# Two transformer layers on one core: phase by phase, against attention in 256 slots with dense units in them

## The chip, the cores and the metric

The program runs on one core of one Trainium2 chip. The time is the device time of one execution, in microseconds. Before the change three executions took 1404.53, 1398.54 and 1398.48 us, so the median is 1398.54 us.

## What is computed

The input x is (4, 512, 512) in float32: four batches of 512 tokens with 512 features. Two layers follow, each with attention and a dense part, with a layer norm ahead of each:

```python
x = x + attn0(layernorm(x))   # 32 heads of 16, full attention, biases on q, k, v and output
x = x + ffn0(layernorm(x))    # one 512x512 product, weights from scales and 5-bit codes, bias
x = x + attn1(layernorm(x))   # 32 heads of 16, causal, rotation of q and k by position
x = x + ffn1(layernorm(x))    # three 512x512 products of +-1 weights, relu between them
```

In attn1 the rotation takes neighbouring features as pairs; all pairs have one frequency, so cos and sin depend on the position alone. The softmax subtracts the row's maximum.

## The kernel before, in words

Everything is float32 in and out. TensorE has no fast product of float32, so operands are split. A dense product uses two parts of type fp32r and three passes (`three_pass`, lines 105 to 107: high by high, low by high, high by low). The score product splits q and k in three bf16 parts and stacks six pairs of them along the contraction: 96 rows for a head of 16, 99 with the rows that subtract the maximum.

The program is a chain of six phases, each over all four batches, with the engines' queues written out by hand inside each:

1. `pre_phase` (layer 0): layer norm, transposes by TensorE, q, k and v of each token tile of 128 (12 products of 512 columns for each), q and k transposed back, split in three parts and stored in DRAM (`qk_parts`, line 228).
2. `attention_phase` (layer 0): 16 groups of 8 heads, each in 8 steps. A *step* is one key tile of 128 for a quad of 4 heads. In a step TensorE makes 4 transposed score tiles with the maximum subtracted (`att_st`, line 820), 4 plain score tiles for the maxima of a later quad (`att_s`, line 809), and the products of the step before with the values (`att_o`, line 836, fp32, four heads side by side in the columns of the array). ScalarE takes the exponentials (line 786), VectorE the maxima (line 738), GpSimd splits the maxima. SyncE issues 12 loads of q and k rows for each quad (line 635) and three copies of the maxima into the last rows (line 641).
3. `post0_phase`: output product and dense part of layer 0. 4. `pre_phase` for layer 1, with the rotation. 5. `attention_phase` for layer 1: causal, so the tiles are 512, 384, 256 and 128 columns wide, and each score tile gets a mask product (line 812). 6. `post1_phase`.

There are 2 layers x 4 batches x 8 quads x 4 key tiles = 256 steps. x and the attention outputs of all batches stay in SBUF. TensorE's queue for a step of layer 0, and SyncE's for a quad, are these lines:

```python
shifted_tile(t, s, buf, 0)
for i in range(2 if causal else 3):
    score_tile(2 * t + 2 + quad, ahead, s % QT, i)
shifted_tile(t, s, buf, 1)
...
score_tile(2 * t + 2 + quad, ahead, s % QT, 3)
shifted_tile(t, s, buf, 3 if causal else 2)
weigh(t, par, s - 1)

def load(t, par, quad, quads=1):
    for rows, n, blocks in ((q_rows, 0, Q_BLOCKS), (k_rows, 1, K_BLOCKS)):
        for i, part in enumerate(blocks):          # 6 blocks each
            sp.dma_start(...)                      # 16 rows of the array, 4 heads x 512
```

Of the kernel before, what the change touches and what calls it, by code (L numbers as in the profile page):

```python
# [9 lines left out]
HEADS = 32  # L10
# [32 lines left out]
IDENT, MASK = 0, P  # L43
COS, SIN, NSIN = 2 * P, 2 * P + QT, 2 * P + 2 * QT
SGN_MUL, SGN_ADD = 2 * P + 3 * QT, 2 * P + 3 * QT + KT
CONSTS = 2 * P + 3 * QT + 2 * KT


def table_of_constants():


    c = np.zeros((P, CONSTS), np.float32)
    r = np.arange(P)
    c[:, IDENT:IDENT + P] = np.eye(P)
    c[:, MASK:MASK + P] = np.where(r[None, :] > r[:, None], NEG, 0.0)
    pos = np.arange(T, dtype=np.float32).reshape(QT, P).T
    c[:, COS:COS + QT] = np.cos(pos)
    c[:, SIN:SIN + QT] = np.sin(pos)
    c[:, NSIN:NSIN + QT] = -np.sin(pos)
    w = np.where(np.arange(C) < EXC, 1.0, -INH).astype(np.float32).reshape(KT, P).T  # L60
    c[:, SGN_MUL:SGN_MUL + KT] = 2.0 * w
    c[:, SGN_ADD:SGN_ADD + KT] = -w
    return c


def wait(eng, sem, value):

    if not (isinstance(value, int) and value <= 0):
        eng.wait_ge(sem, value)


def gated_wait(eng, gate, sem, value):

    eng.wait_ge(sem, value)
    eng.memset(gate[:, :], 0.0)


class Memory:
# [29 lines left out]
def over_batches(eng, tile):  # L110


    for qt in range(QT):
        tile(0, qt, True, True)
    with eng.Fori(1, B - 1) as b:
        for qt in range(QT):
            tile(b, qt, True, True)
    for qt in range(QT):
        tile(B - 1, qt, qt < QT - 1, qt < QT - 2)


def before(b, kt):

    return (b, kt - 1) if kt else (b - 1, QT - 1)
# [3 lines left out]


class QkvWeights:  # L130


    def __init__(self, nc, stack, layer, side):
        m = Memory(nc, stack, f"qkv{layer}", side)
        self.hi = m.sb("w_hi", [P, 3, KT, C], F32R)
        self.lo = m.sb("w_lo", [P, 3, KT, C], F32R)
# [1373 lines left out]
```

## Time and profile before

| | |
|---|---|
| profiled execution, span from first to last instruction | 1394.1 us |
| timed executions (median of 3) | 1398.54 us, 4.4 above the span |
| TensorE busy | 1301.7 us, 93% |
| VectorE busy | 935.4 us, 67% |
| ScalarE busy | 771.6 us, 55% |
| GpSimd busy | 333.1 us, 24% |
| mean granted TensorE clock | 0.967 of full speed |

The profiled execution is listed by its span alone; what lies around it is taken as the difference to the median. "Busy" is time in which at least one instruction of the engine is in flight. Matmuls overlap, so the distance between two starts, not the duration of one, is what a product costs.

### The profile page before, as it was taken

To read this page: it belongs to the slowest core of one execution; us is meant where nothing else is said; L and a number is where in the kernel's file an instruction comes from. 1 tells how busy PE (TensorE), PEld (TensorE's weight loads), DVE (VectorE), ACT (ScalarE), POOL (GpSimd) and SP (SyncE) were. 2 spreads that over 40 slices of the span, in tenths; PEclk is the share of its full clock that TensorE was granted. 3 is DMA by queue.
4 is the path that set the end of the run, shared out by engine and by line. 5 is a ranking of instruction groups with operands and counts; after the bars stand their busy time and mean duration, and the time that the engine had idled before them with its cause. 6 is when DMAs were issued, how large, how long until landed. Compare 5 with 4: busy or idle time off the path is not lost. (4 is left out here: it accounts for less than half of the span.)

```text
span 1394.1 us, 27684 instructions
## 1 busy us (share of the span) xinstructions
PE 1301.7 (93%) x7872; PEld 756.3 (54%) x7872; DVE 935.4 (67%) x1716; ACT 771.6 (55%) x1571; POOL 333.1 (24%) x739
## 2 busy tenths in 40 slices
PE   7999879999999999979989999569999999989997
PEld 5888612333333333258868888334555555457885
DVE  6767567788888888447656666546777777555553
ACT  4333317777777777732125555146777777734443
POOL 0000046411111111134330000356444444400000
PEclk9999959999999999999999999789999999999999
DMA  5433382222222222031102233642223223111101
GB/s 192 137 91 85 93 175 78 64 69 69 65 60 61 68 69 69 16 91 46 60 1 63 74 90 91 132 104 67 79 87 87 79 86 89 41 45 55 48 29 51
DMA packets 141926, 106.52 MB, mean 76 GB/s; under 512 B 16176, under 2 KB 133296, under 8 KB 141872
## 3 DMA queue, kind: packets, MB, share of 16 engines
q1 hardware_dynamic: 140592, 101.65, 26.3%
q0 software_dynamic: 1280, 4.20, 0.8%
q8 instruction: 28, 0.46, 0.1%
q14 instruction: 26, 0.21, 0.1%
HBM read 67.25 MB, written 29.36 MB: 69 GB/s over the span
## 5 line engine op out<-in xcount | busy, mean ns | idle before, releaser
L738 DVE TENSOR_REDUCE att_row_max<-att_s 128x2 f32<-128x1024 f32 (+4 forms) x768 | 514.5, 727 | 148.6 <-PE att_s L812 76.9
L786 ACT ACTIVATE att_probs<-att_st 128x512 f32<-128x512 f32 (+3 forms) x1024 | 488.7, 519 | 186.7 <-PE att_st L820 175.2
L820 PE MATMUL att_st<-att_q_rows,att_k_rows 99*128 99x512 bf16 (+3 forms) x1024 | 342.3, 347 | 12.7 <-DMA att_q_rows<-att_max_rows 6.9
L809 PE MATMUL att_s<-att_k_rows,att_q_rows 96*128 96x512 bf16 (+3 forms) x1024 | 304.4, 356 | 26.6 <-DMA att_k_rows<-qk_parts 23.5
L836 PE MATMUL att_o<-att_probs,att_v_group 128*32 128x512 f32 (+3 forms) x2048 | 233.2, 527 | 6.5 <-POOL att_probs L710 4.4
L820 PEld LDWEIGHTS att_st<-att_q_rows,att_k_rows 99*128 99x128 bf16 x1024 | 94.3, 98 | 257.6 <-ACT att_probs L786 199.2
L809 PEld LDWEIGHTS att_s<-att_k_rows,att_q_rows 96*128 96x128 bf16 x1024 | 101.0, 100 | 93.5 <-issue 28.0
L812 PE MATMUL att_s<-att_maskb,att_identb 128*128 128x128 bf16 x512 | 116.0, 227 | 0.0
L674 POOL MEMSET att_v_group<- 128x1024 f32 x4 | 3.7, 952 | 350.5 <-issue 350.5
L685 POOL TENSOR_TENSOR att_max_parts<-att_row_max,att_zeros 128x16 bf16<-128x16 f32 x64 | 14.1, 220 | 291.0 <-DVE att_row_max L738 290.9
L710 POOL TENSOR_SCALAR_AFFINE_SELECT att_probs<-att_probs 128x512 f32<-128x512 f32 x128 | 81.2, 634 | 0.0
L836 PEld LDWEIGHTS att_o<-att_probs,att_v_group 128*32 128x32 f32 x2048 | 40.6, 108 | 74.0 <-issue 61.6
L351 DVE TENSOR_TENSOR pre_parts<-pre_rest,pre_parts 128x512 bf16<-128x512 f32 x64 | 44.3, 692 | 44.6 <-ACT pre_parts L261 44.6
L261 ACT ACTIVATE pre_parts<-pre_rest 128x512 bf16<-128x512 f32 x64 | 40.4, 631 | 58.5 <-DVE pre_rest L348 58.5
L772 ACT ACTIVATE att_max_rows<-att_t 12x512 bf16<-12x512 bf16 x64 | 36.5, 570 | 48.2 <-PE att_t L845 48.2
L812 PEld LDWEIGHTS att_s<-att_maskb,att_identb 128*128 128x128 bf16 x512 | 52.2, 102 | 17.1 <-issue 1.8
L744 DVE RECIPROCAL att_sums<-att_t 128x16 f32<-128x16 f32 x64 | 16.5, 257 | 64.4 <-PE att_t L854 64.4
L707 POOL TENSOR_TENSOR att_gate<-att_zeros 128x1 f32<-128x1 f32 x128 | 24.7, 193 | 145.4 <-ACT att_probs L786 145.0
L105 PE MATMUL pre_q<-qkv_w_hi,pre_xT_hi 128*128 128x512 f32 x128 | 55.2, 431 | 4.1 <-DVE qkv_w_lo L378 2.7
L1382 PE MATMUL post_h<-post_act_hi,post1w_signs 128*128 128x512 f32 x128 | 51.4, 402 | 2.2 <-DVE post_act_lo L930 2.2
L105 PE MATMUL pre_k<-qkv_w_hi,pre_xT_hi 128*128 128x512 f32 x128 | 53.1, 415 | 0.0
L107 PE MATMUL pre_q<-qkv_w_hi,pre_xT_lo 128*128 128x512 f32 x128 | 52.5, 410 | 0.0
(143 smaller groups left out, 2171.6 us busy)
## 6 DMA issues: line engine op xcount, KB each, us to landing
qk_parts<-pre_parts SPq DMA_DIRECT2D x96, 256.0 KB, 2.7
att_q_rows<-qk_parts SPq DMA_DIRECT2D x360, 64.0 KB, 2.3
att_k_rows<-qk_parts SPq DMA_DIRECT2D x360, 64.0 KB, 2.3
main_x<-in_L_attn_x SPq DMA_DIRECT2D x16, 256.0 KB, 2.6
post0w_a_tile<-main_heads SPq DMA_DIRECT2D x16, 256.0 KB, 2.6
post1w_a_tile<-main_heads SPq DMA_DIRECT2D x16, 256.0 KB, 2.7
out<-main_x POOLq DMA_DIRECT2D x16, 256.0 KB, 2.3
pre_w_raw<-in_L_attn_attn_qkvw SPq DMA_DIRECT2D x3, 1024.0 KB, 6.2
```

The lines of the kernel that those rows point to most:

```text
L105: pe.matmul(out, lhs_hi, rhs_hi, start=first, stop=False)
L107: return pe.matmul(out, lhs_lo, rhs_hi, start=False, stop=last)
L261: act.activation(parts[:, pair, n, 1, :, at:at + P], rest[:, n, :].rearrange("p (g t) -> p g t", g=KT), ACT.Copy)\
L351: dve.tensor_tensor(parts[:, pair, n, 2, :, at:at + P], piece, parts[:, pair, n, 1, :, at:at + P], ALU.subtract).then_inc(l_done[n], 1)
L710: pool.affine_select(diagonal, diagonal, [[0, QH], [1, P]], ALU.is_ge, 0.0, base=0, channel_multiplier=-1).then_inc(masked, 1)
L738: dve.reduce_max(row_max[:, quad, qt:qt + SPAN, h:h + 1], src, AX_X)\
L786: act.activation(probs[:, s % 2, h, q0:T], st_use(s, h)[0][:, q0:T], ACT.Exp, scale=SCALE)\
L809: mm = pe.matmul(s_bank[qt], q_rows[0:QK_ROWS, buf, h, qt * P:(qt + 1) * P], k_rows[0:QK_ROWS, buf, h, 0:n], start=True, stop=not causal)
L812: mm = pe.matmul(s_bank[qt][:, n - P:n], identb[:, :], maskb[:, :], start=False, stop=True)
L820: mm = pe.matmul(bank[:, q0:T], k_rows[0:MAX_ROWS, buf, h, k * P:(k + 1) * P], q_rows[0:MAX_ROWS, buf, h, q0:T], start=True, stop=True)
L836: mm = pe.matmul(o_bank[32 * h:32 * h + 32, q0:T], v_group[:, par, k, s // QT * QH + h, :], probs[:, s % 2, h, q0:T], start=(k == 0), stop ...
L1382: pe.matmul(h_bank[o % 2][:, :], w, act_hi[:, n, k, :], start=(k == 0), stop=False)
```

## The change

The whole kernel is written anew as one block. What it does:

- **One list of 256 slots.** Slot s holds step s of the attention. From slot to slot TensorE's queue is always the same: shifted tile 0, a pair of score tiles for step s + 6, shifted tile 1, the value products of step s - 1, a second pair of score tiles, shifted tiles 2 and 3, and then one dense unit, if the table gives one. A *unit* is a transpose of a token tile (T), one product of 12 passes for q, k, v (Q, K, V), for an output (O), for the layer-0 dense part (F), or one of 8 passes of the layer-1 dense part (H, Y). The table `STAGES` says at which slot each batch's list of units starts: 14 units come before slot 0, 222 lie in the slots, and the last batch's 20 follow from slot 261. 28 of the 128 slots of layer 0 hold a T, 74 a product, 26 nothing. Of those of layer 1, 28 hold a T, 56 a product of 12 passes, 36 one of 8 passes, 8 nothing.
- **Head pairs in fp32r.** q and k have two fp32r parts in place of three bf16, stacked three times: 48 rows for a head, 50 with the maximum's. Two heads lie in array rows 0 to 49 and 64 to 113. A mask product becomes two, of 64 rows each.
- **q and k come out of the product transposed**, so no transposes back. The outputs of attention stay transposed: they and the sums of the exponentials go to DRAM, the sums come back spread over 128 partitions, their reciprocals go out and come back broadcast, and GpSimd multiplies.
- **The root of the layer norm** is a power on GpSimd (`reciprocal_root`), not ScalarE's Sqrt.
- **Rows for a quad.** Layer 0 issues 12 loads for a quad. Layer 1, whose q and k are stored by halves of the rotation, issues 24, of 8 array rows each.
- SyncE's program has 2307 copies in all. x of layer 1 goes through DRAM.

The diff, cut to its core. The first `slot` is TensorE's. `load_rows` and `load_attended` are SyncE's: the rows of quad v are asked for in slot 4(v - 2), when all tiles of quad v - 3 are made, and their first use is in slot 4v - 6; an O unit's copies are asked for two slots ahead of it, and wait until GpSimd has used up the reciprocals of the O unit before (`at_ready`). `attended_high` is ScalarE's, at the end of the slot before an O unit.

```diff
-def over_batches(eng, tile):
-def attention_phase(nc, previous, layer, io, X, heads, parts_dram, parts_out, const, post):
+LEAD = 6
+STAGES = (
+    (START0, 0, 0, 0, FIRST), (PRE0, 0, 1, 0, 2),
...
+    (PRE1, 1, 2, 0, 160), (PRE1, 1, 3, 0, 176),
+    (POST1, 1, 0, 1, 194), (POST1, 1, 1, 1, 214), (POST1, 1, 2, 1, 234),
+    (POST1, 1, 3, 1, STEPS + 5),
+)
+                def slot(s):
+                    j, now = s + LEAD, AT.get(s)
+                    if 0 <= s < STEPS:
+                        shifted_tile(s, 0)
+                    if 0 <= j < STEPS:
+                        score_pair(j, 0)
+                    if 0 <= s < STEPS:
+                        shifted_tile(s, 1)
+                    if 0 < s <= STEPS:
+                        weigh(s - 1)
+                    if 0 <= j < STEPS:
+                        score_pair(j, 1)
+                    if 0 <= s < STEPS:
+                        shifted_tile(s, 2)
+                        shifted_tile(s, 3)
+                    if s % QT == 2 and 0 <= s + 2 < STEPS:
+                        max_transpose((s + 2) // QT)
+                    if now:
+                        dense(now)
...
+                def load_rows(v):         
+                    wait(sp, st_tile, 16 * (v - 2))
...
+                                for e in range(2):
+                                    sp.dma_start(rows[at + 8 * e:at + 8 * e + 8, buf, :, :].bitcast(F32), src)\
+                                      .then_inc(rows_in[buf], 16)
...
+                def load_attended(u):
+                    m, q = order_of("O", u.idx), quads_until(u.layer, u.b)
+                    sp.wait_ge(vals_out, 64 * q)
+                    sp.wait_ge(recs_out, 16 * q)
+                    wait(sp, at_low, m - 1)
+                    wait(sp, at_ready, m)
...
+                    for h in range(8):
+                        sp.dma_start(tmp[h * HD:(h + 1) * HD, 4, :].rearrange("p (g t) -> p g t", g=KT),
+                                     recs_of[h:h + 1, :, :].to_broadcast([HD, KT, P])).then_inc(at_in[m % 2], 16)
...
+                def attended_high(u):
+                    act.wait_ge(at_ready, m + 1)
+                    act.wait_ge(unit_done, slice_free(u.stage, u.n))
```

What stands in the queues shows best in three places. The first is TensorE in the attention of layer 0, one step before the change; `att_o` are the value products.

```order
L820 MATMUL att_st<-att_q_rows,att_k_rows 128x512 x2
L809 MATMUL att_s<-att_k_rows,att_q_rows 128x512 x3
L820 MATMUL att_st<-att_q_rows,att_k_rows 128x512
L809 MATMUL att_s<-att_k_rows,att_q_rows 128x512
L820 MATMUL att_st<-att_q_rows,att_k_rows 128x512
L836 MATMUL att_o<-att_probs,att_v_group 32x512 x4
```

And one slot of the same engine after it, in layer 0, with the start of a V unit (`d`) at its end:

```order
L868 MATMUL st<-q_rows,k_rows 128x512
L851 MATMUL s<-k_rows,q_rows 128x512 x2
L868 MATMUL st<-q_rows,k_rows 128x512
L885 MATMUL o<-probs,v_all 17x512 x4
L851 MATMUL s<-k_rows,q_rows 128x512 x2
L868 MATMUL st<-q_rows,k_rows 128x512 x2
L77 MATMUL d<-xT_hi,w_hi 128x512
L78 MATMUL d<-xT_lo,w_hi 128x512
L79 MATMUL d<-xT_hi,w_lo 128x512
```

The attention's own products are the same in number; the 12 of the unit have moved in behind them.

The second place is SyncE's queue for one quad in a loop of the attention before; the rows between them that only move registers are part of it.

```order
L635 DMA att_q_rows<-qk_parts 16x4x512 x4
L635 ISA
L635 DMA att_k_rows<-qk_parts 16x4x512 x3
L635 ISA
L635 DMA att_k_rows<-qk_parts 16x4x512 x2
L635 ISA
L635 DMA att_k_rows<-qk_parts 16x4x512
L639 ISA
L641 DMA att_q_rows<-att_max_rows 1x4x512 x3
```

The third is the same queue after the change, in layer 1, from slot 192 on, where the O units of batch 0 are near (`tmp` receives outputs and reciprocals, `xa` is x):

```order
L345 DMA q_rows<-qk_parts 8x2x512 x12
L345 DMA k_rows<-qk_parts 8x2x512 x12
L299 DMA xa<-x_dram 128x512
L359 DMA sums_dram<-o_rows 4x512
L362 DMA att_dram<-o_rows 16x512 x4
L316 DMA tmp<-att_dram 128x4x128
L320 DMA tmp<-recs_dram 16x4x128 x8
L299 DMA xa<-x_dram 128x512
L368 DMA sums<-sums_dram 128x16
L316 DMA tmp<-att_dram 128x4x128
L320 DMA tmp<-recs_dram 16x4x128 x8
```

Where 15 copies stood for a quad, 24 row loads now stand ahead of everything else of the quad, and nine copies for each O unit stand between them and the next.

## Rows read from the trace of the kernel before

**Rows 1.** Busy time of each engine, the page's first part.

```profile
PE 1301.7 (93%) x7872; PEld 756.3 (54%) x7872; DVE 935.4 (67%) x1716; ACT 771.6 (55%) x1571; POOL 333.1 (24%) x739
```

**Rows 2.** Windows by phase: length, busy time (instructions) of each engine, PEclk, DMA share, GB/s.

```profile
0.00:48.00 48.00, 38.54 (x175) 30.77 (x176) 32.01 (x69) 19.33 (x36) 0.20 (x4) 1.00 0.51 167
...
173.00:209.00 36.00, 24.31 (x59) 4.98 (x63) 23.62 (x22) 5.71 (x9) 16.64 (x20) 0.50 0.84 179
209.00:583.00 374.00, 371.57 (x2160) 117.52 (x2152) 296.29 (x295) 293.02 (x545) 86.15 (x202) 1.00 0.22 63
...
915.00:1215.00 300.00, 286.46 (x2650) 150.78 (x2649) 214.98 (x534) 217.30 (x548) 154.08 (x445) 0.99 0.26 75
```

**Rows 3.** Timeline of TensorE, attention of layer 0: start, duration, instruction.

```profile
301.13 0.38 PE L809 MATMUL att_s<-att_k_rows,att_q_rows 96*128 96x512 bf16 x1
301.35 0.38 PE L820 MATMUL att_st<-att_q_rows,att_k_rows 99*128 99x512 bf16 x1
301.66 1.07 PE L836 MATMUL att_o<-att_probs,att_v_group 128*32 128x512 f32 x8
302.66 0.39 PE L820 MATMUL att_st<-att_q_rows,att_k_rows 99*128 99x512 bf16 x1
```

**Rows 4.** Timeline of TensorE, a dense product's last two passes and transposes.

```profile
122.07 0.39 PE L106 MATMUL pre_q<-qkv_w_lo,pre_xT_hi 128*128 128x512 f32 x1
122.30 0.40 PE L107 MATMUL pre_q<-qkv_w_hi,pre_xT_lo 128*128 128x512 f32 x1
122.54 0.60 PE L397 MATMUL pre_xT<-main_const,pre_xn 128*128 128x128 f32 x4
122.98 0.60 PE L414 MATMUL pre_kT<-main_const,pre_qk 128*128 128x128 f32 x4
```

**Rows 5.** Groups by shape: ScalarE, VectorE, GpSimd, weight load; mean ns behind busy us.

```profile
L786 ACT ACTIVATE att_probs<-att_st 128x512 f32<-128x512 f32 x640 | 353.3, 597 | 121.7 <-PE att_st L820 118.2
L738 DVE TENSOR_REDUCE att_row_max<-att_s 128x2 f32<-128x1024 f32 x256 | 301.7, 1220 | 71.6 <-PE att_s L809 70.9
L930 DVE TENSOR_TENSOR post_act_lo<-post_relu,post_act_hi 128x512 fp32r<-128x512 f32 x32 | 22.1, 692 | 37.0 <-ACT post_act_hi L1239 37.0
L503 POOL TENSOR_TENSOR main_x<-main_x,post0w_bias 128x512 f32 x12 | 15.3, 1278 | 0.0
L105 PEld LDWEIGHTS pre_k<-qkv_w_hi,pre_xT_hi 128*128 128x128 f32 x128 | 24.0, 188 | 4.4
```

**Rows 6.** Timeline of SyncE's queue, a quad of layer 0 and the next.

```profile
290.91 2.73 SPq L635 DMA_DIRECT2D att_q_rows<-qk_parts  x6
293.82 2.73 SPq L635 DMA_DIRECT2D att_k_rows<-qk_parts  x6
296.79 1.85 SPq L641 DMA_DIRECT2D att_q_rows<-att_max_rows  x3
303.24 0.95 SPq L635 DMA_DIRECT2D att_q_rows<-qk_parts  x2
```

**Rows 7.** The same in layer 1, and 16 broadcast loads outside any loop.

```profile
1017.83 2.74 SPq L635 DMA_DIRECT2D att_q_rows<-qk_parts  x6
...
1027.39 2.73 SPq L635 DMA_DIRECT2D att_q_rows<-qk_parts  x6
...
200.18 7.63 SPq L478 DMA_DIRECT2D att_scales<-in_L_ffn_q_scales  x16
```

**Rows 8.** SyncE's issues by line: duration ns min/median/max.

```profile
L635 SPq DMA_DIRECT2D att_q_rows<-qk_parts x372: 316/374/704, 173.0 to 1190.8; - x186
L641 SPq DMA_DIRECT2D att_q_rows<-att_max_rows x192: 572/573/776, 196.6 to 1214.7; - x192
```

**Rows 9.** DMA issues: KB each, median us to landing.

```profile
att_k_rows<-qk_parts SPq DMA_DIRECT2D x360, 64.0 KB, 2.3
post0w_a_tile<-main_heads SPq DMA_DIRECT2D x16, 256.0 KB, 2.6
```

**Rows 10.** Timeline, TensorE's first dense product of all.

```profile
9.64 0.76 PE L105 MATMUL pre_q<-qkv_w_hi,pre_xT_hi 128*128 128x512 f32 x1 [2.71 <-DVE qkv_w_lo L378]
```

**Rows 11.** Timeline of TensorE, masks and narrow tiles of layer 1.

```profile
1004.56 0.22 PE L809 MATMUL att_s<-att_k_rows,att_q_rows 96*128 96x128 bf16 x1
1004.62 0.22 PE L812 MATMUL att_s<-att_maskb,att_identb 128*128 128x128 bf16 x1
1004.67 0.33 PE L809 MATMUL att_s<-att_k_rows,att_q_rows 96*128 96x384 bf16 x1
1004.84 0.22 PE L812 MATMUL att_s<-att_maskb,att_identb 128*128 128x128 bf16 x1
```

More of the change, by code:

```diff
@@ L1 @@
+from collections import namedtuple
 from contextlib import ExitStack
@@ L14 @@
 QT = T // P
-TILES = B * QT
-GROUPS = B * KT
-GH = P // HD
 QH = 4
-PARTS = 3
+PARTS = 2
+HALF = 64
 NEG = -1e30
@@ L107, in three_pass @@
     return pe.matmul(out, lhs_lo, rhs_hi, start=False, stop=last)
-def over_batches(eng, tile):
[L113 to L136, printed above, removed]
@@ new lines, with list_units @@
+END = STEPS + 5 + len(POST1) + 1
+SIDE_BANKS = 4
+def list_units():
+    units, on_bank, turn = [], {}, 0
+    for stage, (plan, layer, b, _, slot) in enumerate(STAGES):
+        for i, (kind, n) in enumerate(plan):
+            alone = not 0 <= slot + i < STEPS
+            bank = turn % SIDE_BANKS if alone else 0
+            turn = turn + 1 if alone else 0
+            units.append(Unit(kind, layer, b, n, slot + i, len(units), bank, on_bank.get(bank, -1), stage))
+            on_bank[bank] = len(units) - 1
+    return units
@@ new lines, with pieces_until, raw_slots, at @@
+PIECE_AT = {slot: i for i, (_, _, _, slot) in enumerate(PIECES)}
+def pieces_until(name):
+    return max(i for i, p in enumerate(PIECES) if p[0] == name) + 1
+def raw_slots(i):
+    def at(i):
+        name, n, k, _ = PIECES[i]
+        if name == "ffn":
+            return (0, 1)
+        if name == "sign":
+            return (n % 2,) if k == 0 else ()
+        return (k % 2,)
+    name, n, k, _ = PIECES[i]
+    own = (n % 2,) if name == "sign" else at(i)
+    return own, [sum(r in at(j) for j in range(i)) + (1 if r in at(i) else 0) for r in own]
@@ L389, in _ @@
+                for s in range(FIRST - 1, END + 1):
+                    slot(s)
             @block.tensor
@@ new lines, in shifted_tile @@
+                def shifted_tile(i, h):
+                    layer, _, _, _, k = of_step(i)
+                    q0, v, at = (k * P if layer else 0), i // QT, HALF * (h % 2)
+                    if k == 0 and h == 0:
+                        pe.wait_ge(max_in, 32 * (v + 1))
+                    if i == 0 and h < 2:
+                        pe.wait_ge(bank_free, side[1 + h])
+                        pe.wait_ge(minus_in, 16 * 12)
+                    wait(pe, exp_done, QH * i + h - 1)
+                    pe.matmul(st_bank[h % 2][:, q0:T], k_rows[at:at + MAX_ROWS, v % 3, h // 2, k * P:(k + 1) * P],
+                              q_rows[at:at + MAX_ROWS, v % 3, h // 2, q0:T], start=True, stop=True).then_inc(st_tile, 1)
@@ L1479 @@
+                pe.wait_ge(const_in, 16)
+                for s in range(FIRST, END + 1):
+                    slot(s)
 TURNED = ("L0_ffn_q_scales", "L0_ffn_q_vals", "L1_attn_wq", "L1_attn_wk", "L1_attn_wv")
```

1853 lines of the change are left out of this document (714 added, 1139 removed).

## The prediction

> **What bounds the kernel now.** The page's first part comes first: TensorE is busy 93% of the span, no other engine above 67% [rows 1]. The windows by phase then show where it isn't the same story: in the attention of layer 0 TensorE is busy 371.57 of 374 us, ScalarE 293.02, VectorE 296.29; in that of layer 1, 286.46 of 300, 217.30 and 214.98; in the gap ahead of the first attention the core stands on DMA (share 0.84) and the granted clock is 0.50, the lower level of 1.2 GHz [rows 2]. So the phases with attention leave ScalarE and VectorE a fifth idle and the dense phases more, but TensorE nowhere has a large hole. Putting dense units into attention slots can't hide TensorE's work behind itself. What can be won is transposes, the gaps between phases, and array time of the score products. What can be lost is seen in SyncE's timeline: a quad of layer 0 repeats every 303.24 - 290.91 = 12.33 us, one of layer 1 every 1027.39 - 1017.83 = 9.56 us [rows 6, 7], and six loads take 2.73 us of that queue. An issue is work of 0.374 us by its median [rows 8], and loads follow each other at (2.73 - 0.37)/5 = 0.47 us. The 16 outside any loop give (7.63 - 0.42)/15 = 0.48 [rows 7], so it isn't the loop's registers.
>
> **The prices.** A pass of fp32r and 512 columns: 122.30 - 122.07 = 0.23 us; four transposes 122.98 - 122.54 = 0.44 [rows 4]. A unit of 12 passes is 2.8 us, one of 8 is 1.9. A bf16 tile: 301.35 - 301.13 = 0.22. The value products of a step take 302.66 - 301.66 = 1.00, and start 0.09 later than a tile would: 1.1 in all [rows 3]. They hold eight instructions, which run side by side in the columns of the array. A mask product costs 1004.67 - 1004.62 = 0.05 [rows 11]. An exponential is 0.60, a maximum over two tiles 1.22, an evacuation on VectorE 0.69, a product of 512 columns on GpSimd 1.28 [rows 5]. A copy lands 2.3 us after its issue, one of 128 partitions 2.6 [rows 9].
>
> **TensorE's part of a slot.** The unknown is whether the two heads of a pair, in different halves of the array's rows, run side by side. No row shows halves of rows; the nearest are the value products in column groups, which do [rows 3]. Side by side, layer 0 has four pairs of 0.23 and 1.1, 0.1 for maxima: 2.1. But shifted tile 3 waits for the slot's second exponential, behind an evacuation: 0.6 + 2 x 0.6 + 0.4 of a tile's latency + 0.2 to issue = 2.4. I take 2.5. One after the other it is 8 x 0.23 + 1.1 + 0.1 = 3.1. In layer 1 the mean width is 320 columns: tiles 8 x 0.17, masks 8 x 0.05, value products 0.7, the rest 0.2 give 2.7 apart, and I take 2.1 side by side. I choose side by side, since the row nearest to it does so. A weight load of fp32r lasts 188 ns [rows 5], two in 0.23 only if they overlap too; that is why I stay above the sum.
>
> *The Trainium skill, "TensorE: Matmul & The Clock Gate", Part 3, says that small-K products in distinct row groups run concurrently. By it the total below stands; if the rule failed for fp32r, it would be the 1616 of the first rival.*
>
> **Layer 0.** 74 slots with a product: 2.5 + 2.8 = 5.3, 392 us. 28 with a T: the transpose waits for the layer norm behind VectorE's evacuation (1.5 us into the slot), a maximum 1.2 and the normalization 0.6, then 0.5: 3.85, 108 us. 26 empty ones: rows of quad v are asked for after slot 4v - 9 and needed in slot 4v - 6. Twelve issues and a landing, 12 x 0.47 + 2.3 + 0.1 = 8.0 us, exceed two empty slots of 2.8, and the copies of the maxima (0.6 to copy, 2 x 0.6 to issue [rows 8], 2.3) exceed one slot by 1.9. A quad is 8.0 + 5.6 + 0.5 + 1.9 = 16 us, 4.0 a slot: 104 us. The O units of three batches wait 5 us each for their copies, 15; the first row loads of layer 1 add 5. Sum 624.
>
> **Layer 1.** Here the 24 loads decide: 24 x 0.47 + 2.3 + 0.1 = 13.7 us between the end of slot 4v - 9 and the start of 4v - 6, which TensorE can fill with one unit and two slots, 3 x 2.8 + 2 x 2.1 = 12.6 at best. Then come two slots without the last unit, 2 x 2.1 + 2.8 = 7.0: 20.7 us a quad where it was 9.56 [rows 7] and a share of dense work.
> - The three `PRE1` stages: three such quads, 62.1, one with T slots, 13.7 + 5.5 = 19.2, and 5 us where SyncE stands at a store of the last K unit while rows are due: 86.3 each, 259.
> - A `POST1` stage begins with four O units. From the trigger: 24 issues 11.3, x 0.5, five stores 2.4, nine loads 4.2, landing 2.6, GpSimd 1.3 = 22.3. Each further O costs 9 x 0.47 + 2.6 + 1.3 = 8.1, because the reciprocals have one buffer and the load waits for GpSimd; ScalarE stands at `attended_high` meanwhile, so the exponentials wait too. The fourth one's loads are issued at 22.3 + 2 x 8.1 + 4.2 = 42.7; the next rows arrive at 42.7 + 13.7 = 56.4. Four more quads of 5, 13.7 + 6.2, 13.7 + 6.2, 13.7 + 6.2 = 64.7 follow: 121 us for 20 slots; three stages 363.
> - `POST0` of batch 3 is such a chain with one more step on GpSimd: slots 144 to 159 come to 108.
> - The last slots need no rows: + 5.
> Sum 735. SyncE's own time in layer 1 bears it out: 32 quads x (24 + 7) x 0.47 + 2 x 0.6 = 505, and some 260 other copies 122, together 627 of 735.
>
> **Ends.** Before slot 0: the first product starts near 17 us (9.64 before [rows 10], with three more tiles and 12 small copies of 0.6 ahead of the third weight load), four Q and K units to 29, their parts out and 12 row loads back to 37, six slots of 3.9 behind VectorE: 60. After slot 255: the last quad's outputs go out 0.6 + 2.8, sums back 2.9, reciprocals 0.3 + 2.8, nine loads 6.8, GpSimd and ScalarE 3.2 = 20; three more O units at 8.1, the last 5 at the low clock, T and norm 5, then H, H, Y of 7.6 each with 2.8 between and a last store of 3: 88. Slots after waits run part of their products at 1.2 GHz, where a pass is dearer; 10 us as an estimate.
>
> Sum 60 + 624 + 735 + 88 + 10 = 1517 span. Against 1394.1 it is +123; the median lies 4.4 above the span. I forecast 1520.
>
> **Rivals.**
> - *Heads one after the other*: + 0.6 x 102 slots in layer 0, and 2 x 0.6 x 32 quads in layer 1, + 99: **1616**. For it: the 188 ns weight load, serial in one port. Against: the columns' case.
> - *Slots faster than before: the issue is cheap.* If straight code issues a copy at 0.30 us, below its shortest row of 316 ns [rows 8], each 0.1 us saves 24 x 0.1 x 28 quads = 67 in layer 1, 14 in the O chains and 4 elsewhere, 85; 0.17 less gives **1370**. It decides below 0.33 us. Then loads fit behind units and TensorE, busy 93% before, is the bound again with fewer transposes and no phase gaps of 30 us. Against: 0.48 for 16 copies outside loops.
> - *Loads of 8 rows are dearer* than those of 16: copies of the maxima take 0.573 and follow at (1.85 - 0.57)/2 = 0.64 [rows 6, 8]; + 0.17 x 24 x 28 = 114: **1631**. Against: they also read SBUF, which may be the reason.
> - *No change*: small misses in all terms meet near 1398.
>
> *The Trainium skill, "DMA: Bandwidth & Descriptors", Anatomy of one DMA, puts the sequencer's dispatch at about 50 ns. The trace disagrees, with 374 ns an issue; by the page the loads would hide wholly and the change would land where TensorE's work alone sets it, near 1200 as an estimate from that page's figure and my slots.*
>
> **How the numbers follow.** Forecast 0.46 (own range 1460 to 1580), one after the other 0.24, dearer loads 0.13, cheap issue 0.13, no change 0.04. The range leaves out the cheap issue and some of the two dear cases together: 1430 to 1660. 0.5% is 7 us, about what a measurement of this kernel tells from no change. Faster 0.13, same 0.03, slower 0.84.
>
> **What would show it.** In layer 1 of the changed profile: waits of TensorE's score tiles for `q_rows`/`k_rows`, some 1 to 8 us for each quad; SyncE's issues back to back, x24 in about 11 us; waits of ScalarE for GpSimd ahead of O units, about 8 us apart. In layer 0: slots with a product of 5.3 us, score pairs starting together. Wrong it would be if TensorE is busy over 90% in layer 1, or if SyncE's issues come closer than 0.4 us.

## The result, and the profile after

The changed kernel takes 1560.77 us (median of 4 runs, 1559.37 to 1567.53), the kernel before in the same session 1398.51. The ratio is 1.1161, 95% interval 1.1131 to 1.1192: slower by 11.6%. The forecast was 1520, with a range of 1430 to 1660. The profiled execution has a span of 1565.8 us.

The first part of the page, which answers to [rows 1]:

```profile
PE 1285.3 (82%) x7744; PEld 746.7 (48%) x7744; DVE 813.3 (52%) x1104; ACT 657.3 (42%) x1357; POOL 481.1 (31%) x766
```

TensorE is busy 1285.3 us where it was 1301.7, 16.4 us less, at a lower mean granted clock (0.896, before 0.967). But it idles 1565.8 - 1285.3 = 280.5 us where it idled 1394.1 - 1301.7 = 92.4. The whole loss is idle time, 188.1 us more of it. No other engine is above 52%. The windows by part (ahead of slot 0, the 128 slots of layer 0, those of layer 1 up to the start of slot 255, the rest) say where; columns as in [rows 2]:

```profile
0.00:69.40 69.40, 42.62 (x164) 30.36 (x164) 36.95 (x54) 14.51 (x24) 4.99 (x19) 0.95 0.51 157
69.40:728.00 658.60, 587.30 (x3218) 299.48 (x3218) 414.01 (x490) 349.84 (x649) 185.53 (x236) 0.95 0.38 110
728.00:1472.60 744.60, 604.93 (x4185) 380.27 (x4185) 342.59 (x528) 281.20 (x664) 265.53 (x483) 0.86 0.29 85
1472.60:1565.80 93.20, 50.43 (x180) 36.57 (x180) 19.74 (x33) 11.76 (x22) 25.00 (x28) 0.73 0.16 49
```

TensorE's idle time is 26.8, 71.3, 139.7 and 42.8 us in the four. Where it idles more, the granted clock is lower: 0.95, 0.95, 0.86, 0.73.

A slot of layer 0 with a product, on TensorE, answers to [rows 3]:

```profile
233.82 0.50 PE L868 MATMUL st<-q_rows,k_rows 50*128 50x512 f32 x1
...
239.09 0.50 PE L868 MATMUL st<-q_rows,k_rows 50*128 50x512 f32 x1
239.09 0.73 PE L851 MATMUL s<-k_rows,q_rows 48*128 48x512 f32 x2
239.43 0.40 PE L868 MATMUL st<-q_rows,k_rows 50*128 50x512 f32 x1
239.76 0.62 PE L885 MATMUL o<-probs,v_all 128*17 128x512 f32 x4
```

The slot lasts 239.09 - 233.82 = 5.27 us. Its shifted tile and the first score tile start in the same hundredth, and after four tiles the value products start, 239.76 - 239.09 = 0.67 us behind the first tile.

What TensorE waits for in layer 1 (us in total, times, longest):

```profile
PE o L885 <- POOL probs L580: 66.7, 24, 11.3
PE s L851 <- DMA k_rows<-qk_parts: 33.2, 12, 6.3
PE st L868 <- DMA q_rows<-max_rows: 15.3, 6, 6.0
PE d L909 <- DVE tmp L645: 9.5, 15, 1.8
```

The score tiles wait for rows 12 times in layer 1, 33.2 us in all. The largest wait is another: the value products (`o`) wait for GpSimd's mask. The mask isn't slow (0.64 us); it stands behind the multiplication of an O unit in GpSimd's queue, and that one waits for its copies. GpSimd, from slot 146 on, the first O unit of a stage:

```profile
831.24 1.26 POOL L513 TENSOR_TENSOR tmp<-tmp 128x512 f32<-128x512 f32 x1 [15.60 <-DMA tmp<-recs_dram]
...
834.93 0.64 POOL L580 TENSOR_SCALAR_AFFINE_SELECT probs<-probs 128x512 f32<-128x512 f32 x1
```

And SyncE in the same stretch. 24 row loads are asked for, then stores, and only at 825.09 the outputs and reciprocals, which end at 829.31:

```profile
813.85 4.05 SPq L345 DMA_DIRECT2D q_rows<-qk_parts  x12
817.93 4.06 SPq L345 DMA_DIRECT2D k_rows<-qk_parts  x12
822.04 0.36 SPq L299 DMA_DIRECT2D xa<-in_L_attn_x  x1
```

```profile
825.09 0.38 SPq L316 DMA_DIRECT2D tmp<-att_dram  x1
825.52 3.79 SPq L320 DMA_DIRECT2D tmp<-recs_dram  x8
```

Two things are to be seen here. The 24 loads of 8 rows take 8.14 us, one each 0.34 us; [rows 6] and [rows 7] had 0.47. And the eight broadcast loads of reciprocals take 3.79 us, 0.47 each. The queue doesn't have one price for a copy.

### The profile page after: what moved, and what is told of

Read it like the earlier page. It is cut to its first block, busy times and chain, and to the rows that moved or that the text cites. A ratio compares the mean times of both kernels' runs of the same rounds, so it can differ in the third digit from the quotient of the medians.

```text
span 1565.8 us, 22847 instructions
## 1 busy us (share of the span) xinstructions
PE 1285.3 (82%) x7744; PEld 746.7 (48%) x7744; DVE 813.3 (52%) x1104; ACT 657.3 (42%) x1357; POOL 481.1 (31%) x766
## 4 chain that ended last, share of the span: by engine, by line
PE 50%; SPq 18%; DVE 8%; DMA 7%; issue 7%; POOL 6%; ACT 3%; POOLq 0%; DVEq 0%; ACTq 0%
PE o L885 8%; PE d L77 7%; PE st L868 7%; PE d L78 6%; PE d L79 6%; SPq L345 6%; SPq L320 6%; PE s L851 5%; DVE row_max L624 3%; SPq L339 3%; DMA tmp<-recs_dram 2%; PE s L895 2%; PE d L946 2%; PE d L947 2%; DMA k_rows<-qk_parts 2%
## 5 line engine op out<-in xcount | busy, mean ns | idle before, releaser
L769 ACT ACTIVATE probs<-st 128x512 f32<-128x512 f32 (+3 forms) x1024 | 479.8, 516 | 459.3 <-PE st L868 453.5
L624 DVE TENSOR_REDUCE row_max<-s 128x2 f32<-128x1024 f32 (+3 forms) x512 | 513.5, 1015 | 145.1 <-PE s L855 105.2
L868 PE MATMUL st<-q_rows,k_rows 50*128 50x512 f32 (+3 forms) x1024 | 333.8, 437 | 63.9 <-ACT probs L769 39.1
L851 PE MATMUL s<-k_rows,q_rows 48*128 48x512 f32 (+3 forms) x1024 | 287.0, 451 | 46.7 <-DMA k_rows<-qk_parts 42.5
L885 PE MATMUL o<-probs,v_all 128*17 128x512 f32 (+3 forms) x2048 | 244.4, 551 | 68.9 <-POOL probs L580 68.7
L851 PEld LDWEIGHTS s<-k_rows,q_rows 48*128 48x128 f32 x1024 | 124.0, 193 | 244.7 <-issue 173.2
L868 PEld LDWEIGHTS st<-q_rows,k_rows 50*128 50x128 f32 x1024 | 156.0, 198 | 165.7 <-issue 69.4
L77 PE MATMUL d<-w_hi,xT_hi 128*128 128x512 f32 x296 | 135.2, 457 | 18.0 <-issue 17.6
L78 PE MATMUL d<-w_lo,xT_hi 128*128 128x512 f32 x296 | 125.4, 424 | 0.0
L79 PE MATMUL d<-w_hi,xT_lo 128*128 128x512 f32 x296 | 123.9, 419 | 0.0
L801 ACT ACTIVATE xT_hi<-tmp 128x512 fp32r<-128x512 f32 x32 | 20.2, 630 | 194.3 <-POOL tmp L513 115.1
```

The costliest lines, as they stand in the source:

```text
L77: pe.matmul(out, lhs_hi, rhs_hi, start=first, stop=False)
L78: pe.matmul(out, lhs_hi, rhs_lo, start=False, stop=False)
L79: return pe.matmul(out, lhs_lo, rhs_hi, start=False, stop=last)
L624: dve.reduce_max(row_max[:, v % 2, qt, first:first + 2], s_banks[:, 2 * i:2 * i + 2, 0:n], AX_X)\
L769: act.activation(probs[:, i % 2, h, q0:T], st_bank[h % 2][:, q0:T], ACT.Exp, scale=SCALE)\
L851: mm = pe.matmul(s_banks[:, bank, 0:n], q_rows[at:at + QK_ROWS, v % 3, pair, qt * P:(qt + 1) * P], k_rows[at:at + QK_ROWS, v % 3, pair, 0: ...
```

## The experiments

Each kernel is the changed kernel with one edit, until the last ones. Kernels of one group ran on one chip; the kernel before was at 1400.25, 1399.01, 1400.32 and 1399.61 us in the four groups, and the ratios are to it. The changed kernel's own ratio is 1.1161, and a ratio less by 0.01 is 14 us. Differences in us are taken from the ratios; those by stage or slot come from one profiled execution of each kernel.

**1. Half the row loads.** The rotated halves are stored head by head, and `load_rows` of layer 0 serves both layers.

```diff
-sp.dma_start(parts_dram[u.layer, u.b, n, part, (u.n - 1 + e) * P:(u.n + e) * P, :],
+dst = parts_dram[u.layer, u.b, n, part, (u.n - 1) * P:(u.n + 1) * P, :]
+dst = dst.rearrange("(h e i) t -> e h i t", e=2, i=8)[e]
+sp.dma_start(dst,
...
-return sum(16 * (12 if q < QUADS // 2 else 24) for q in range(v % 3, v + 1, 3))
+return sum(16 * 12 for q in range(v % 3, v + 1, 3))
```

> Edit: the rotated halves of q and k of layer 1 are stored in DRAM head by head, so a quad of layer 1 needs 12 loads of 16 array rows, where the changed kernel has 24 of 8 rows. Nothing is left out. Row theory (the forecast's: an issue costs 0.47 us whatever its shape, and the 24 loads set the time of a quad in layer 1): 12 issues fewer x 0.47 = 5.6 us a quad, 28 quads, -157 us less what TensorE's own work then keeps, so about -130, near 1430 us. O-chain theory (the trace after shows 8-row loads 0.34 us apart and waits of the score tiles for rows of 33 us in all in layer 1; the time goes in the chains of O units): 24 x 0.34 = 8.2 us against 12 x 0.53 = 6.4 us, at most 1.8 us a quad, mostly beside TensorE's work: -5 to -25, 1535 to 1556 us.

Measured: 1523.7 us, ratio 1.0912 (1.0864 to 1.0959), about -35 us. That is about a quarter of what the forecast's theory asks for, and more than the chain theory allowed. The loads of a quad on SyncE's queue in layer 1:

```profile
992.03 2.65 SPq L339 DMA_DIRECT2D q_rows<-qk_parts  x6
994.73 2.76 SPq L339 DMA_DIRECT2D k_rows<-qk_parts  x6
```

They take 5.5 us where 24 took 8.1: twelve issues fewer save 2.7 us, not 5.6. 28 quads x 2.7 = 75 us of SyncE's time, of which about half is won. It is not won where the forecast has it. From trace to trace the three `PRE1` stages, where the rows were to decide each quad, go from 260 to 250 us only; the three `POST1` stages, where the row loads stand ahead of the O units' copies, from 371 to 341.

**2. No reciprocals.** The loop of eight broadcast loads is left out, and GpSimd multiplies by a constant.

```diff
-for h in range(8):
-    sp.dma_start(tmp[h * HD:(h + 1) * HD, 4, :]..., recs_of[h:h + 1, :, :].to_broadcast([HD, KT, P])).then_inc(at_in[m % 2], 16)
-step = pool.tensor_tensor(vals, vals, tmp[:, 4, :], ALU.mult)
+step = pool.tensor_scalar(vals, vals, 1.0 / 256, None, ALU.mult)
```

> Edit: an O unit loads the attention outputs alone, without the eight broadcast loads of reciprocals; GpSimd multiplies by a constant. So the division by the sums of the exponentials is left out of the computation; all else stays, the reciprocals are still made and stored. O-chain theory: the slots of O units and the slot ahead of each stage's first exceed 5.3 us by 51 us in layer 0 and by 110 us in layer 1, and an O unit's load falls from 4.2 + 2.6 us to 0.4 + 2.6 us: -110 us or more, near 1450 us. Row theory (the forecast's terms): the chain of 8.1 us for each further O falls to 4.3, twelve times, the first of each stage by 3.8, the tail by 15: -88 at most, and less if TensorE waits for rows next: -50, near 1510 us.

Measured: 1475.5 us, ratio 1.0537 (1.0507 to 1.0567), -87 us: the largest price of any one thing. (GpSimd's own step became slower by it, 1.50 us in place of 1.27.) It is near the forecast's own bound for this (-88) and below the -110 of the chain theory, since the first O unit of a stage still waits behind 24 row loads: the slots 146 and 194, 22.4 and 24.4 us in the changed kernel, are still 20.8 and 20.3. Issues and transfers went together here, so this run doesn't tell them apart; experiment 6 moves the same bytes with fewer issues.

**3. The mask ahead.** In GpSimd's slot, `mask(s)` moves in front of `attended(soon)`.

```diff
+if STEPS // 2 <= s < STEPS:
+    mask(s)
 if soon and soon.kind == "O":
     attended(soon)
...
-if STEPS // 2 <= s < STEPS:
-    mask(s)
```

> Edit: in GpSimd's slot of layer 1 the mask of the step stands ahead of the O unit's multiplication, which waits for copies; before it stood behind. Nothing is left out. O-chain theory with GpSimd's order as a part of it: the 67 us that the value products wait for the mask go, and part comes back, since the multiplication now starts after the mask: -20 to -40 us, near 1530 us. O-chain theory with SyncE's copies alone: the wait only moves from the value products to the dense product behind them, 0 to -5 us. Row theory: 0.

Measured: 1571.87 us, ratio 1.1238 (1.1198 to 1.1279): no gain, if anything 11 us slower. The longest of TensorE's waits after it:

```profile
PE st L868 <- ACT probs L769: 84.5, 52, 10.1
PE s L851 <- DMA k_rows<-qk_parts: 41.8, 13, 6.7
```

The wait for the mask falls from 68.7 us over the whole kernel to 7.1, and the shifted tiles wait 84.5 us for exponentials where they waited 39.1. ScalarE stands at `attended_high` for the same multiplication (115.1 + 79.2 us in the trace after). The largest wait in the list named an engine whose place in the order cost nothing. The multiplication itself waits for the copies.

**4. The two score tiles of a pair exchanged.**

```diff
-for odd in (1, 0):
+for odd in (0, 1):
```

> Edit: the two score tiles of a pair are issued in the other order, so that shifted tile 0 and the first score tile use the same half of the array's rows, and shifted tile 1 and the second the other half. Nothing is left out. Heads side by side (neighbours in different halves overlap): the first four tiles of a slot become three array times in place of two, +0.23 us in each slot of layer 0 and about +0.15 us plus masks in layer 1, up to +48 us, less in slots that wait anyway: +20 to +35 us, near 1588 us. Heads one after the other whatever the order: 0 us.

Measured: 1568.74 us, ratio 1.1222 (1.1179 to 1.1265), which overlaps the changed kernel's interval. TensorE in the same slot, 37, whose start is 233.17:

```profile
233.17 0.50 PE L868 MATMUL st<-q_rows,k_rows 50*128 50x512 f32 x1
233.18 0.73 PE L851 MATMUL s<-k_rows,q_rows 48*128 48x512 f32 x2
233.51 0.40 PE L868 MATMUL st<-q_rows,k_rows 50*128 50x512 f32 x1
233.84 1.05 PE L885 MATMUL o<-probs,v_all 128*17 128x512 f32 x8
```

Four tiles still take 0.67 us. So either the halves don't matter, or a tile of the free half passes one that waits. The next run decides the first.

**5. All tiles in one half.** Every score and shifted tile reads rows 0 to 49, so the odd heads' scores are left out and the even heads' are made twice.

```diff
-at, bank = HALF * odd, 2 * i + odd
+at, bank = 0, 2 * i + odd
...
-q0, v, at = (k * P if layer else 0), i // QT, HALF * (h % 2)
+q0, v, at = (k * P if layer else 0), i // QT, 0
```

> Edit: every score tile and every shifted tile reads array rows 0 to 49, so that no two of them are in different halves. The scores of the odd heads are left out: each even head is computed twice. Halves decide (two tiles overlap only if they are in different halves of the array's rows): eight tiles of 0.23 us in place of four times; a slot of layer 0 with a product goes from 5.3 to 5.9 to 6.2 us, that is +0.6 to +0.9 us in 74 slots and a share of it elsewhere: +70 to +100 us, near 1640 us. Halves don't matter (as exchanging the two tiles of a pair did not, +8 us with overlapping runs): 5.3 us a slot, 0 us.

Measured: 1791.13 us (1762.32 to 1801.9; too wide a spread for a ratio). Even the lowest is 202 us above the changed kernel. The profiled execution took 1789.41. Its slot 37, at a granted clock of 1.00:

```profile
297.37 0.49 PE L868 MATMUL st<-q_rows,k_rows 50*128 50x512 f32 x1
297.71 0.62 PE L851 MATMUL s<-k_rows,q_rows 48*128 48x512 f32 x2
298.17 0.40 PE L868 MATMUL st<-q_rows,k_rows 50*128 50x512 f32 x1
298.50 1.05 PE L885 MATMUL o<-probs,v_all 128*17 128x512 f32 x8
```

```profile
297.20:303.50 6.30, 6.30 (x30) 3.64 (x28) 3.11 (x3) 2.81 (x5) 0.45 (x2) 1.00 0.24 85
```

Four tiles take 298.50 - 297.37 = 1.13 us in place of 0.67, that is 0.23 us more for each of two tiles, one after the other. Halves decide: heads in different halves do run side by side in fp32r. With experiment 4 it follows that exchanging neighbours doesn't matter; how the hardware orders them isn't shown. The slot becomes 6.2 us, 0.9 more, where the first rival had 0.6 for it. In the 74 slots with a product of layer 0 that is 67 us; the layer took 789 us in place of 659. At least a part of the rest comes with the granted clock, whose mean is 0.833 to 0.856 in the four executions, against 0.895 to 0.904. A window over slots that hold little but attention:

```profile
190.00:260.00 70.00, 67.51 (x188) 27.94 (x188) 28.09 (x27) 28.01 (x50) 1.64 (x8) 0.50 0.17 46
```

TensorE is busy 67.51 of 70 us there and the clock is at its lower level, 1.2 GHz, throughout. In the changed kernel slots of this kind ran at 1.00 (window 190 to 210 of its trace). What lowered it isn't settled.

*The Trainium skill, "TensorE: Matmul & The Clock Gate", Part 3, says that small products in distinct row groups run concurrently. These two runs agree, with 0.67 against 1.13 us for four tiles.*

**6. Reciprocals in four loads** of 128 partitions x 128 elements.

```diff
-for h in range(8):
-    sp.dma_start(tmp[h * HD:(h + 1) * HD, 4, :]..., recs_of[h:h + 1, :, :].to_broadcast([HD, KT, P]))
+for g in range(KT):
+    sp.dma_start(tmp[:, 4, g * P:(g + 1) * P], recs_of[g].unsqueeze(1).to_broadcast([8, HD, P]))
```

> Edit: the reciprocals of an O unit come in 4 loads of 128 partitions x 128 elements, where the changed kernel has 8 of 16 partitions x 512. Nothing is left out. Count decides (0.47 us an issue): 4 x 0.47 = 1.9 us fewer for each of 32 O units, of them some 16 lie on a chain of O units and each stage's first on it too: -25 to -45 us, near 1525 us. Size decides (an issue costs what its pieces cost: 64 pieces of 512 bytes in the one, 128 in the other): 8 x 0.47 = 3.8 us stay 3.8 us, 0 to -5 us.

Measured: 1529.83 us, ratio 1.0944 (1.0913 to 1.0974), -30 us, inside what count predicts. But a load isn't 0.47 us here. SyncE's queue:

```profile
1095.13 2.80 SPq L320 DMA_DIRECT2D tmp<-recs_dram  x4
...
1103.32 2.46 SPq L320 DMA_DIRECT2D tmp<-recs_dram  x4
```

Four take 2.5 to 2.8 us, 0.63 each, against 0.47 for one with fewer partitions. Half the issues save a third of the time.

**7. O units' copies on ScalarE's queue.** `load_attended` is moved to ScalarE, behind `attended_high` (for the O unit of slot 112 one slot later).

> Edit: the nine copies of an O unit are issued by ScalarE, behind its split of the O unit before (for the O unit of slot 112 one slot later), not by SyncE behind 24 row loads and five stores. Nothing is left out. SyncE's order decides: the first O unit of a stage in layer 1 no longer waits for 8.2 + 2.4 us of other issues, 4 x 10 = -40 us, a further one starts 0.4 us earlier, and the rows of the next quads come 4 to 8 us earlier in these stages, -20 more: near 1500 us. ScalarE's issues decide (nine of 0.4 us and more stand ahead of the next exponentials, 32 times 4 us): +30 us, near 1590 us.

Measured: 1543.9 us, ratio 1.1024 (1.0976 to 1.1072), -19 us. Each theory holds in part, in one layer: from slot 128 to 255 it takes 712 us where the changed kernel took 744.6, and from 0 to 128 672 in place of 658.5. In layer 0 the exponentials stand behind nine issues, and shifted tiles wait 48.3 us for them there, where they waited 33.6.

**8. Four at once**: experiments 1, 6 and 7, and two buffers for the reciprocals.

```diff
-tmp = sb("tmp", [P, 5, T])
+tmp = sb("tmp", [P, 6, T])
...
-step = pool.tensor_tensor(vals, vals, tmp[:, 4, :], ALU.mult)
+step = pool.tensor_tensor(vals, vals, tmp[:, 4 + m % 2, :], ALU.mult)
```

> Edit: together the 12 row loads of layer 1, the 4 loads of reciprocals, ScalarE as the queue of the O units' copies, and two buffers for the reciprocals. Nothing is left out. If the parts add: -37 (measured for the rows), -35, -60 and for the second buffer up to 2 us for each of 20 further O units: 1560 - 37 - 35 - 60 - 30 = 1400, the kernel before. If they share one chain, what is left is the landing, GpSimd's 1.3 to 3.6 us and ScalarE's 0.6 for each O unit: 1450 us.

Measured: 1484.74 us, ratio 1.0599 (1.057 to 1.0629), -79 us. The parts don't add: 35 + 30 + 19 is already 84, so the second buffer gives nothing to be seen here. Windows around slot 194, the first O unit of a stage:

```profile
1076.00:1079.00 3.00, 2.27 (x17) 0.86 (x9) 0.69 (x1) 1.75 (x4) 0.00 (x0) 1.00 1.12 287
1079.00:1082.00 3.00, 0.00 (x0) 0.00 (x0) 0.00 (x0) 0.00 (x0) 0.00 (x0) 0.80 1.14 160
1082.00:1085.00 3.00, 0.00 (x0) 0.00 (x0) 0.00 (x0) 0.00 (x0) 0.00 (x0) 0.50 0.98 167
```

The 16 DMA engines are full (a share of 1.12 and 1.14), no computing engine works for 6 us, and the clock falls to 0.50. SyncE's last row load is issued by 1080.63, and the tile that waits for these rows starts at 1087.88, where the median from issue to landing is 2.2 us. Two queues asked here at once, but it doesn't take two to fill the engines: with one queue, experiment 1 shows nearly the same share ahead of its slot 194.

```profile
1074.00:1077.00 3.00, 2.05 (x26) 1.25 (x24) 1.47 (x3) 2.48 (x5) 0.78 (x2) 0.83 0.94 266
1077.00:1080.00 3.00, 3.00 (x16) 0.85 (x16) 0.68 (x2) 0.19 (x1) 0.00 (x0) 0.50 0.99 277
```

So in these bursts the transfers themselves come next behind the issue; how much time they cost wasn't measured apart from it.

**9. O units' copies first.** SyncE issues them ahead of the row loads for the first two O units of a stage, three slots ahead of the unit.

```diff
+for u in UNITS:
+    if u.kind == "O" and u.slot - o_lead(u) == s and u.n < 2 and u.slot < STEPS:
+        load_attended(u)
 if s > 0 and s % QT == 0 and s // QT + 2 < QUADS:
     load_rows(s // QT + 2)
```

> Edit: SyncE still issues the nine copies of each O unit, but for the first two O units of a stage ahead of the quad's 24 row loads, five stores and the rest of its slot, and three slots ahead of the unit in place of two. Nothing is left out. Order decides: the slot of a stage's first O unit, 20.6 to 24.4 us in layer 1 in four stages, loses the 8.2 us of row loads and 2.4 us of stores ahead of it, 4 x 10 = -40 us, and a few us in layer 0; 1515 to 1525 us. Only the sum of issues decides: the row loads are 4 to 8 us later in the same places and the score tiles wait for them instead: 0 to -10 us, near 1555 us.

Measured: 1552.46 us, ratio 1.1081 (1.1019 to 1.1143), -11 us, with intervals that still overlap (the changed kernel's is 1.1131 to 1.1192). So the sum of issues decides, nearly. TensorE's waits:

```profile
PE s L858 <- DMA k_rows<-qk_parts: 85.7, 16, 15.1
...
PE o L892 <- POOL probs L587: 11.8, 19, 3.4
```

The wait for the mask falls from 68.7 us over the whole kernel to 11.8, and that for rows grows from 42.5 to 85.7. Slot 146 is 24.0 us where it was 22.4. SyncE owes both at the same time, and its order only says which comes late.

**10. Less to issue, in a better order**: experiments 1, 6 and 9, two buffers for the reciprocals, the bias of layer 0 added to x ahead of the multiplication on GpSimd, and two copies for the prologue's twelve.

```diff
-for buf in range(3):
-    for pair in range(2):
-        sp.dma_start(k_rows[at:at + PARTS, buf, pair, :].bitcast(F32), o_rows[0:PARTS, :])
+sp.dma_start(k_rows[at:at + PARTS, :, :, :].rearrange("p b u t -> p (b u) t").bitcast(F32),
+             o_rows[0:PARTS, :].unsqueeze(1).to_broadcast([PARTS, 6, T]))
```

> Edit: together the 12 row loads of layer 1 (-37 us alone), the reciprocals in 4 loads (-31 alone) and in two buffers, O units' copies ahead of the row loads, on GpSimd the bias added to x ahead of the multiplication in layer 0, and the 12 small copies of the prologue as 2. Nothing is left out. If the parts add: 1561 - 37 - 31 - 40 (order) - 20 (second buffer, -1.7 us for some 12 further O units) - 12 (bias, 1.27 us for 12 O units) - 9 (prologue) = 1410 us. If the chains of O units vanish wholly, the slots give 128 x 4.5 = 580 us for layer 0, 128 x 4.5 = 580 for layer 1, 60 and 85 for the ends: 1305 us. If they share one chain: 1450 us.

Measured: 1459.08 us, ratio 1.0406 (1.0385 to 1.0426), -106 us: above all three cases, nearest to one shared chain. The prologue gained nothing (slot 0 starts at 69.5 us in both), though its twelve copies took 10.95 us of the queue and the two take 5.20. The third weight load behind them starts at 18.7 and 18.6 us all the same, since it waits for VectorE's split of the first weights, which ends at 18.70.

**11. Two more steps.** In layer 1, x for an O unit is loaded two slots later, so that SyncE doesn't stand at the store of the unit before, and `POST0` of batch 2 starts at slot 114. The copies of this stage's first two O units are also asked for three slots ahead, where experiment 10 had two.

```diff
-    (PRE1, 1, 0, 0, 96), (POST0, 0, 2, 1, 112),
+    (PRE1, 1, 0, 0, 96), (POST0, 0, 2, 1, 114),
```

> Edit: the kernel of the run `together` with two more: in layer 1 the load of x for an O unit is asked for two slots later, so that SyncE doesn't stand about 2 us at each store of the unit before, and the POST0 stage of batch 2 starts at slot 114 in place of 112, where its first copies no longer wait for the last K unit. Nothing is left out. SyncE's standing decides: 2 stages x 4 x 2 = 16 us of its time at the first O units of stages, of which 8 to 12 are gained, and 11.7 + 7.3 + 16.7 us of slots 111, 112 and 114 fall to 5.3 each, some 15 to 20: 1459 - 25 = 1434 us. If the landing decides: -5, 1454 us.

Measured: 1436.58 us, ratio 1.0264 (1.0247 to 1.0281), -20 us against experiment 10, near the expected -25. From trace to trace the three `POST1` stages, which only the later loads of x touch, give 22 of 32 us: what SyncE waits for while others queue behind it costs time like what it issues. It is the best kernel found and still 2.6% slower than before. Its first part of the page:

```profile
PE 1237.0 (86%) x7744; PEld 722.0 (50%) x7744; DVE 810.9 (57%) x1104; ACT 657.8 (46%) x1357; POOL 482.6 (34%) x766
```

The same 7744 instructions keep TensorE busy 48 us less than in the changed kernel, with a mean granted clock of 0.940 in place of 0.896. So a stall seems to cost twice: its own length, and slower products behind it.

**12. ScalarE's queue again**, for the O units of layer 1 alone, on top of experiment 11.

> Edit: `together_2`, and in layer 1 ScalarE issues the O units' five copies. Nothing is left out. If SyncE's issues decide: -15 to -20 us against together_2, near 1417. If the DMA engines decide (their share was 1.12 and 1.14 in the stretches of 1076 to 1082 us where both queues issued, in the run all_three, against 0.22 to 0.43 with one queue): the same, 1434. If ScalarE's standing decides (it waits for GpSimd and issues 2.9 us for each O unit ahead of its exponentials): +5 to +15.

Measured: 1455.6 us, ratio 1.0384 (1.0337 to 1.0432), +17 us. A second queue no longer helps. TensorE's wait for rows falls from 52.1 to 39.6 us and that for exponentials, which stand behind ScalarE's five issues, grows from 24.2 to 32.6; these two don't add up to the loss, and what does wasn't found.

## Why the forecast came near, and which of its steps failed

By its own terms, against the profiled span of 1565.8:

| term | forecast | trace after |
|---|---|---|
| ahead of slot 0 | 60 | 69.5 |
| layer 0, 128 slots | 624 | 658.5 |
| slot with a product / with T / empty | 5.3 / 3.85 / 4.0 | median 5.3 / mean 3.7 / mean 3.7 |
| O chains in layer 0 | 15 | about 45 |
| layer 1, 128 slots | 735 | 744.6 to the start of slot 255 |
| three `PRE1` stages | 259 | 260 |
| three `POST1` stages | 363 | 371 (140.5, 112.5, 118.1) |
| `POST0` of batch 3 | 108 | 105 |
| after slot 255 | 88 | 93.2 from its start |
| low clock | 10 | more, see below |

The four parts came out 9.5, 34.5, 10 and 5 us longer than forecast, where 10 had been put aside for the low clock. Within layer 1 misses cancelled: the three `POST1` stages were forecast at 121 each.

**Right, and shown:** heads side by side (experiment 5), the 5.3 us slot, the chain of O units in layer 1. A further O unit was to cost 8.1 us; GpSimd's multiplications in the `POST1` stages start 7.2 to 9.8 us apart. SyncE's queue behind the last slot, with nothing else in the way, has its first two loads of outputs 7.47 us apart:

```profile
1484.05 0.37 SPq L316 DMA_DIRECT2D tmp<-att_dram  x1
1484.47 3.78 SPq L320 DMA_DIRECT2D tmp<-recs_dram  x8
1488.35 0.37 SPq L299 DMA_DIRECT2D xa<-x_dram  x1
1491.52 0.38 SPq L316 DMA_DIRECT2D tmp<-att_dram  x1
```

**Wrong: "Here the 24 loads decide".** This step of layer 1 failed, though its stages came out at 260 for 259. The price of 0.47 us was carried over from loads of 16 rows x 4 heads [rows 6]; loads of 8 rows x 2 heads take 0.34, so that the rows are asked for in 8.1 us, not 11.3. The forecast had named issues closer than 0.4 us as a sign that it was wrong, and this sign came. It is the cheap issue of the second rival, almost at the point where it was to decide (0.33). Nor did the score tiles wait for rows at each quad: they did 12 times in layer 1, 33.2 us in all. A `PRE1` quad still lasts about 21 us, because four slots do it without any wait for rows:

```profile
984.72 0.50 PE L868 MATMUL st<-q_rows,k_rows 50*128 50x512 f32 x1
...
989.76 0.44 PE L868 MATMUL st<-q_rows,k_rows 50*128 50x384 f32 x1
...
1006.14 0.50 PE L868 MATMUL st<-q_rows,k_rows 50*128 50x512 f32 x1
```

1006.14 - 984.72 = 21.4 us for slots 172 to 175, each with a product of 12 passes, the first 5.04 us. TensorE's own work, 20.57 us of it, and the small waits for mask and maxima give that number, and the forecast's window of 13.7 + 7.0 = 20.7 gave it too. Two different sums met, and that was luck. Had the window set the time, experiment 1 would have won some 130 us; it won 35. The rival "cheap issue" failed as well: its 0.34 us came true and its gain didn't, because it took every saved 0.1 us of issue for a saved 0.1 us of the quad.

**Too small: the O chains of layer 0**, 15 forecast. Slots 50 and 82 took 15.6 and 15.7 us where 5.3 is a product slot, and slots 111 to 114 exceed it by 22 together. GpSimd shows why; its multiplications for the O units of slots 49 and 50:

```profile
297.85 1.30 POOL L513 TENSOR_TENSOR tmp<-tmp 128x512 f32<-128x512 f32 x1 [3.88 <-DMA tmp<-recs_dram]
299.22 1.04 POOL L520 TENSOR_TENSOR tmp<-tmp,qkv_bias 128x512 f32<-128x512 f32 x1
...
310.64 1.26 POOL L513 TENSOR_TENSOR tmp<-tmp 128x512 f32<-128x512 f32 x1 [7.91 <-DMA tmp<-recs_dram]
```

In layer 0 the reciprocals' buffer is free only after the bias (1.04 us more), and here the next copies also stood behind other work of SyncE: they were asked for at 304.18, nearly 4 us after 300.26. The two are 12.8 us apart, while TensorE's slots are 5.3.

**Too small: the low clock**, 10 forecast. In the trace after, 106 of 1072 spacings between the passes of a product are above 0.35 us where 0.23 is the rule; together they are 24 us longer, in dense products alone. And the kernel of experiment 11, with a higher clock, needs 48 us less of TensorE's busy time. The waits that go with the low clock look like this in the windows, from slot 146 on:

```profile
819.00:831.00 12.00, 1.93 (x8) 1.04 (x8) 1.45 (x2) 0.79 (x2) 0.00 (x0) 0.50 0.43 117
831.00:836.00 5.00, 0.38 (x4) 0.15 (x8) 0.25 (x1) 1.18 (x3) 4.68 (x6) 0.50 0.27 85
```

TensorE works 2.3 of 17 us, at the lower level of 1.2 GHz.

**Not forecast:** that GpSimd, waiting for copies, holds the mask of layer 1 behind itself, up to 11.3 us; experiments 3 and 9 show it is a symptom of the late copies, since this wait went and the time stayed.

**Too small: ahead of slot 0**, 60 forecast, 69.5 measured. The first product was to start near 17 us. It starts at 21.78, because the last of its four tiles waits behind VectorE's split of the weights:

```profile
16.21 2.49 DVE L709 TENSOR_TENSOR w_lo<-probs,w_hi 128x512 fp32r<-128x512 f32 x4
21.78 0.76 PE L77 MATMUL d<-xT_hi,w_hi 128*128 128x512 f32 x1 [1.46 <-DVE xT_lo L652]
```

The rows are back at 41.9 us in place of 37, and the six slots ahead of slot 0 take 27.6 us in place of 23.4.

**Left open:** why the clock stayed at 1.2 GHz in the attention slots of experiment 5; and the time left in the best kernel, where TensorE waits 52.1 us for rows in 9 places while the DMA engines' share reaches 0.90. Whether fewer bytes for the rows would bring it below 1398 wasn't tried.

## What to carry to other kernels

Take the price of an issue from a copy of the same shape, and ask of a sum that agrees with the measurement whether another sum gives it too. Work that is filled into slots needs all its copies in time on one in-order queue: count for each burst what is issued, what the queue waits for, and what stands behind it on every engine that waits for a copy. Here TensorE's busy time became 16 us shorter and its idle time 188 us longer. The edits that took issues or waits out of SyncE's queue paid most, 20 to 87 us each; changing the order alone gave 11, not clear of the noise. They don't add up: the best kernel, with most of them, won 126 us and is still 2.6% slower than before.

## What the runs showed of the hardware

- A copy's issue on SyncE's queue takes 0.34 us for 8 array rows x 2 x 512 elements (trace after), 0.45 for 16 rows x 2 x 512 (experiment 1), 0.47 for a broadcast to 16 partitions x 4 x 128 (trace after), 0.63 for a broadcast to 128 partitions x 128 (experiment 6). The trace before had 0.47 for 16 rows x 4 x 512 and 0.64 for one row x 4 x 512 out of SBUF.
  *The Trainium skill, "DMA: Bandwidth & Descriptors", Anatomy of one DMA, puts the sequencer's dispatch at about 50 ns for a copy that GpSimd issues. The forecast held this against SyncE's issues, which are another path. For these the cheapest shape took 0.34 us, and the page's figure can't be set against it.*
- Bursts of copies fill the DMA engines from one queue as well as from two: the share reached 0.94 and 0.99 with SyncE's queue alone (experiment 1), 1.12 and 1.14 with ScalarE's beside it (experiment 8).
- Heads of 48 to 50 rows in different halves of the array run side by side in fp32r: four tiles of 512 columns in 0.67 us, 1.13 in one half, and the order of neighbours doesn't matter.
